# Attention on one Trainium2 core: the output projection cut into two parts, the residual one step later

## The chip, the core and the metric

The kernel runs on 1 core of one Trainium2 chip. The metric is device time in microseconds (us) of one execution, the median of several runs. The engines are TensorE (PE in the rows, its weight loads PEld), VectorE (DVE), ScalarE (ACT), GpSimd (POOL) and SyncE (SP), which issues DMAs.

## What is computed

Thirty-two images are turned into 36 tokens each by a strided convolution and a deformable one, 128 text tokens are looked up in a quantised table, and the 164 tokens of each sample go through one local attention and a two-layer spline network. The change concerns the attention:

```python
def _L0_attn_ref(x, Wq, bq, Wk, bk, Wv, bv, Wo, bo):     # x: 32 x 164 x 192, 12 heads of 16
...
        scores = jnp.einsum('bhqd,bhkd->bhqk', q, k) * SCALE
...
        scores = jnp.where(allowed[None, None], scores, -jnp.inf)     # |query - key| <= 64
        attn = jax.nn.softmax(scores, axis=-1)
        out = jnp.einsum('bhqk,bhkd->bhqd', attn, v)
        out = out.transpose(0, 2, 1, 3).reshape(B, N, D)
        return out @ Wo + bo
...
    h = h + _L0_attn_ref(_layernorm(h, axis=-1), ...)
    h = h + _L0_ffn_ref(_layernorm(h, axis=-1), L0_ffn_w1, L0_ffn_w2)
```

## The kernel before

The program runs three stages one after the other: the tokens, the attention (`attend_phase`) and the spline network. The attention takes the 32 samples in 16 pairs, t = 0 to 15; in a pair it works on sample i = 0 in its first half and on i = 1 in its second half. The work of several samples is in flight at once. While the scores by key of sample a = 2t + i are made and mixed, the scores by query of sample a + 1 are made for their maxima, the output projection of sample a - 2 runs, and the input of the next pair is transposed and projected to queries, keys and values. Each engine has its own instruction list in program order (`pair` in the blocks of TensorE, VectorE and ScalarE), with waits on semaphores between them.

On TensorE a half has four steps, q = 0 to 3. At q = 0 and q = 2 stands `keys_scores` (lines 1364, 1352, 1374, tile `scores_by_key`). Each step has `queries_scores` (lines 1329 and 1352, tile `scores_by_query`), one block of scores whose maximum VectorE takes (`maximum`, line 1021). There is one buffer for these blocks: the block of step q waits until the maximum of step q - 1 has been taken (`pe.wait_ge(maxed, ...)`). Behind the block of q = 0 comes `project_out` (line 1408): six products with 82 x 192 results, each run as two matmuls, so twelve in the trace. In the first half `turn_x` at q = 1 transposes the normalised input of the next pair (line 1294, two groups of four), and the query projections follow at q = 2 (line 1301 on).

On VectorE `residual` (line 1073) adds the projection to the saved input rows, into `attend_h`; ScalarE then issues the store of h. `invert` (line 1059) takes the reciprocals of the softmax sums. These go a long way: ScalarE copies the mixed result out of PSUM (line 1187), SyncE writes its sums to DRAM (line 930) and reads them back in another layout (line 935, tile `deform_rows`), VectorE inverts them, and SyncE writes and spreads the inverses (lines 941, 948). The reciprocal of the previous pair's second sample stands at q = 1 of the first half, ahead of `low_x` (line 1044), which splits the transposed input into high and low parts.

All small results of TensorE (projections, transpositions, mixes) share two PSUM banks, `attend_spare`, in a fixed rotation written out as numbers: even uses take bank 0, odd uses bank 1. A use may start when the one before it in its bank has been emptied:

```python
X, Q, K_, V = (1, 2), (3, 4, 5), (8, 9, 10), (12, 14)
Y, MAX, MIX = (0, 11), (7, 15), (6, 13)
```

`Y` is the output projection. In the first half it is use 0, in bank 0; the next use of that bank is `X[1]` = 2, the second group of transpositions. In the second half it is use 11, in bank 1, and the next use there is the mix, 13. The waits for it are in `claim`; `residual` is what empties a `Y`.

Of the kernel before, what the change touches and what calls it, by code (L numbers as in the profile page):

```python
# [814 lines left out]
def attend_phase(nc, c, front, a, vis_scr, txt_scr, h_scr, w_raw, w1_in, total_scr, rec_scr):  # L815
# [14 lines left out]
    with ExitStack() as stack:  # L830
# [35 lines left out]
        filled = [sem(f"spare_filled{i}") for i in range(2)]  # L866
# [133 lines left out]
        def _(dve):  # L1000
# [78 lines left out]
            def pair(tt, u, first=False, more=True, more2=True):  # L1079

                t = 2 * tt + u
                last = isinstance(t, int) and t == PAIRS - 1
                spline = isinstance(t, int) and t == PAIRS - 2
                v = 1 - u
                splits = SPLIT0 + SPLITS * t
                for i in range(2):
                    nxt = 2 * t + i + 1
                    if not first:
                        weigh(t - 1, i)
                    if i == 1:  # L1090
                        invert(t, 0)
                    if i == 1 and more2:
                        norm_in(tt + 1, u)
                    if i == 1 and spline:
                        front.norm_in(nc, dve, 0)
                    for q in range(4):
                        if q == 3 and i == 1 and more2:
                            norm_out(tt + 1, u, use(t, X[1]))
                        if i == 0 or more:
                            maximum(nxt, q)  # L1100
                        if q == 0 and not first:
                            residual(tt - 1 if u == 0 else tt, v, i, use(t, (Y_LAST if last else Y)[i]))
                        if q == 1:
                            if i == 0 and not first:
                                invert(t - 1, 1)
                            if i == 0 and more:
                                for j in range(2):
                                    low_x(t + 1, j, use(t, X[j]))
                        if q == 2 and i == 0 and more:
                            low_q(v, 0, use(t, Q[0]), splits + 1)  # L1110
                            low_q(v, 1, use(t, Q[1]), splits + 2)
                    if i == 0 or more:
                        double(nxt)
                    if i == 1 and spline:
                        front.norm_out(nc, dve, 0, True)
                    if i == 0 and more:
                        low_q(v, 2, use(t, Q[2]), splits + 3)
                    if i == 0 or more:
                        low_max(use(t, MAX[i]), splits + (8 if i == 1 else 4 if more else 1))
                    if i == 0 and more:  # L1120
                        for g in range(HG):
                            low_k(v, g, use(t, K_[g]), splits + 5 + g)
# [146 lines left out]
        def _(pe):  # L1269
# [130 lines left out]
                if c == 1:  # L1400
                    last.then_inc(filled[bank], 1)

            def project_out(a, i, at):
                bank = claim(at)
                pe.wait_ge(weighed, a + 1)
                for n in range(2):
                    for g in range(HG):
                        last = nc.tensor.matmul(xb[0:ROWS, bank, n * D:(n + 1) * D],
                                                oT[i][:, g, n * ROWS:(n + 1) * ROWS],
                                                wo[:, g, :], start=(g == 0), stop=(g == HG - 1))  # L1410
                last.then_inc(filled[bank], 1)

            def finish(t, a, u):

# [9 lines left out]
            def pair(tt, u, first=False, more=True):  # L1424
                t = 2 * tt + u
                v = 1 - u
                for i in range(2):
# [6 lines left out]
                    for q in range(4):  # L1434
# [6 lines left out]
                            keep_going(18, xb[:, claim(use(t, X[0])), 0:HG * P])  # L1441
                        if nxt:
                            queries_scores(a + 1, w, 1 - i, q)
                        if q == 0 and not first:
                            project_out(a - 2, i, use(t, Y[i]))
                        if q == 1 and i == 0 and more:
                            for j in range(2):
                                turn_x(t + 1, j, use(t, X[j]))
# [632 lines left out]
```

## Time and profile before

| what | us |
|---|---|
| median of 3 runs | 2440.65 |
| lowest, highest run | 2412.9, 2459.31 |
| the profiled execution | 2409.67 |
| its span, first to last instruction | 2408.0 |
| TensorE busy in it | 2288.0 (95%) |
| VectorE, ScalarE, GpSimd busy | 1877.4, 1397.2, 249.9 |

The profile is of one execution, and its times are counted from the start of its span. The mean granted clock of TensorE over the span is 0.977 of full speed; the clock has two levels, 2.4 GHz (1.00 in the rows) and 1.2 GHz (0.50). The attention lies between about 335 and 850 us. TensorE's busy time is modelled: matmuls overlap, so the start of the next group tells more than the length of one. A number in brackets at the end of a row is idle time of the engine ahead of it and what ended it.

### The profile page before, as it was taken

How to read it: one execution, taken by the hardware profiler on the slowest of the kernel's cores; microseconds unless marked ns; L12 is line 12 of the kernel's file. 1: busy time of each engine (PE TensorE's matmuls, PEld its weight loads, DVE VectorE, ACT ScalarE, POOL GpSimd, SP SyncE). 2: the span in 40 equal slices, each digit the busy share in tenths (PEclk: the TensorE clock that was granted, in tenths of full speed). 3: DMA queues.
4: the chain of work that ended last, by engine and by line, in shares of the span. 5: the costliest groups of instructions: out<-in, count | busy, mean ns of one | idle time of the engine just before them, and what ended most of it. 6: DMA issues, size and time to landing. Idle time of an engine off the chain costs nothing.

```text
span 2408.0 us, 48738 instructions
## 1 busy us (share of the span) xinstructions
PE 2288.0 (95%) x19971; PEld 2141.5 (89%) x19971; DVE 1877.4 (78%) x2364; ACT 1397.2 (58%) x1391; POOL 249.9 (10%) x133
## 2 busy tenths in 40 slices
PE   6699989999999889999999999989999999999999
PEld 5366877777777789999999999989999999999999
DVE  7699756666666487766766767689999999999995
ACT  5489213444444554435435344588888888888881
POOL 7622000000000021211211111000000000000000
PEclk9799998999999899999999999999999999999999
DMA  6655241111111100000000000210000000000000
GB/s 204 186 148 154 61 152 34 47 46 45 46 46 47 36 22 27 20 15 27 20 25 18 19 27 24 91 59 23 25 22 22 23 23 23 23 23 23 23 19 10
DMA packets 99326, 115.82 MB, mean 48 GB/s; under 512 B 15271, under 2 KB 90551, under 8 KB 98487
## 3 DMA queue, kind: packets, MB, share of 16 engines
q1 hardware_dynamic: 79087, 89.38, 12.3%
q10 hardware_dynamic: 16520, 14.34, 2.0%
q0 software_dynamic: 3616, 10.54, 1.7%
q8 instruction: 87, 1.43, 0.2%
q14 instruction: 16, 0.13, 0.0%
HBM read 83.36 MB, written 30.86 MB: 47 GB/s over the span
## 4 chain that ended last, share of the span: by engine, by line
PE 64%; issue 0%; DVE 0%
PE spline_acc L1915 27%; PE spline_acc L1888 10%; PE spline_acc L1887 10%; PE spline_acc L1889 9%; PE spline_acc L1909 5%; PE spline_acc L1911 2%; PE spline_xT L764 0%; DVE spline_f L1664 0%; DVE spline_weights_low L1647 0%; DVE spline_x L1734 0%; DVE spline_x L1737 0%
## 5 line engine op out<-in xcount | busy, mean ns | idle before, releaser
L1915 PE MATMUL spline_acc<-spline_weights,spline_f 128*128 128x192 f32 x3936 | 672.1, 328 | 0.0
L1915 PEld LDWEIGHTS spline_acc<-spline_weights,spline_f 128*128 128x128 f32 x3936 | 637.3, 190 | 0.0
L1888 PE MATMUL spline_acc<-spline_f,spline_weights_high 128*128 128x328 f32 x1536 | 482.7, 314 | 0.0
L1887 PE MATMUL spline_acc<-spline_f,spline_weights_high 128*128 128x328 f32 x1536 | 480.1, 313 | 2.5 <-DVE spline_weights_low L1647 2.5
L1889 PE MATMUL spline_acc<-spline_f,spline_weights_low 128*128 128x328 f32 x1536 | 476.6, 310 | 0.0
L1887 PEld LDWEIGHTS spline_acc<-spline_f,spline_weights_high 128*128 128x128 f32 x1536 | 290.1, 189 | 2.8 <-DVE spline_weights_low L1647 2.8
L1888 PEld LDWEIGHTS spline_acc<-spline_f,spline_weights_high 128*128 128x128 f32 x1536 | 289.2, 188 | 0.0
L1889 PEld LDWEIGHTS spline_acc<-spline_f,spline_weights_low 128*128 128x128 f32 x1536 | 289.0, 188 | 0.0
L1909 PE MATMUL spline_acc<-spline_weights_split,spline_f_high 128*128 128x384 f32 x656 | 218.2, 389 | 8.2 <-issue 8.2
L1664 DVE SCALAR_TENSOR_TENSOR spline_f<-spline_front 128x984 fp32r<-128x984 f32 x128 | 145.5, 1177 | 100.3 <-PE spline_acc L1889 94.9
L1021 DVE TENSOR_REDUCE attend_max<-scores_by_query 82x6 f32<-82x876 f32 x128 | 136.3, 1065 | 51.8 <-PE scores_by_query L1352 51.0
L1817 ACT ACTIVATE spline_hid<-spline_acc 128x328 f32<-128x328 f32 x64 | 28.2, 445 | 243.5 <-PE spline_acc L1889 243.5
L1911 PE MATMUL spline_acc<-spline_weights_split,spline_f_low 128*128 128x192 f32 x656 | 164.6, 251 | 0.0
L1194 ACT ACTIVATE attend_probs<-scores_by_key 82x1752 f32<-82x1752 f32 x64 | 104.3, 1630 | 92.3 <-PE scores_by_key L1374 92.3
L1664 DVE SCALAR_TENSOR_TENSOR spline_f<-spline_n,spline_a 128x984 fp32r<-128x984 f32 x64 | 75.6, 1181 | 99.6 <-PE spline_acc L1889 98.8
L1675 DVE SCALAR_TENSOR_TENSOR spline_f<-spline_front 128x1536 f32<-128x1536 f32 x84 | 146.9, 1749 | 0.0
L1675 DVE SCALAR_TENSOR_TENSOR spline_f<-spline_n,spline_b 128x1536 f32<-128x1536 f32 x80 | 140.0, 1749 | 0.0
L1909 PEld LDWEIGHTS spline_acc<-spline_weights_split,spline_f_high 128*128 128x128 f32 x656 | 124.0, 189 | 8.5 <-issue 8.5
L1911 PEld LDWEIGHTS spline_acc<-spline_weights_split,spline_f_low 128*128 128x128 f32 x656 | 125.7, 192 | 0.0
L574 ACT ACTIVATE spline_front<-spline_front,pixel_neg 120x576 f32<-120x576 f32 x160 | 109.7, 763 | 13.3 <-DMA spline_front<-pos_scr 13.3
L1782 ACT ACTIVATE spline_s<-spline_xn,spline_offset 128x512 f32<-128x512 f32 x160 | 101.9, 707 | 7.9 <-DMA spline_xn<-hid_scr 6.4
L1329 PEld LDWEIGHTS scores_by_query<-attend_k,attend_q 32*82 32x82 f32 x1536 | 67.9, 151 | 40.3 <-DVE attend_max L1021 25.2
(229 smaller groups left out, 4262.4 us busy)
## 6 DMA issues: line engine op xcount, KB each, us to landing
spline_front<-pos_scr SPq DMA_DIRECT2D x32, 540.0 KB, 4.3
hid_scr<-spline_hid SPq DMA_DIRECT2D x64, 164.0 KB, 1.8
spline_xn<-hid_scr SPq DMA_DIRECT2D x41, 256.0 KB, 3.1
attend_spread<-rec_scr SPq DMA_DIRECT2D x128, 61.5 KB, 2.2
pix_scr<-spline_front SPq DMA_DIRECT2D x32, 225.0 KB, 3.3
spline_weights_raw<-w SPq DMA_DIRECT2D x1, 6144.0 KB, 21.7
spline_weights<-w SPq DMA_DIRECT2D x4, 1536.0 KB, 6.1
spline_x<-h_scr SPq DMA_DIRECT2D x41, 96.0 KB, 1.9
```

The costliest lines, as they stand in the source:

```text
L574: nc.scalar.activation(dy[u][0:PIXC, part, :].rearrange("p (k n) -> p k n", k=TAPS), p[:, 0], ACT.Abs, bias=neg[0:PIXC, part:part + 1])
L1021: nc.vector.tensor_reduce(mx[0:ROWS, n, 2 * h:2 * h + 2, 0:HG], sc[0:ROWS, :, 0:SW].rearrange("p j (g n) -> p j g n", n=SPAN), AX_X, ALU.m ...
L1194: nc.scalar.activation(prT[0:ROWS, c, :, FROM[c]:FROM[c] + SPAN].rearrange("p (j g) n -> p j g n", j=4), tp[0:ROWS, :, 0:SW].rearrange("p ...
L1664: nc.vector.scalar_tensor_tensor(f[j % RING][:, part * HC:(part + 1) * HC], n_[u][:, cols], MAGIC + i, v[:, cols], ALU.is_equal, ALU.mult) ...
L1675: nc.vector.scalar_tensor_tensor(dst[:], n, MAGIC + i, v, ALU.is_equal, ALU.mult).then_inc(f_ready, 1)
L1782: nc.scalar.activation(dst[:, r * HID:(r + 1) * HID].rearrange("p (c n) -> p c n", c=CH), x2[u], ACT.Identity, bias=bias2[:, r:r + 1], sca ...
L1887: nc.tensor.matmul(z, high, x_high, start=start, stop=False)
L1888: nc.tensor.matmul(z, high, x_low, start=False, stop=False)
L1889: last = nc.tensor.matmul(z, low, x_high, start=False, stop=stop)
L1909: nc.tensor.matmul(acc2[:, u, 0:2 * D], f_high[i][:, cols], w2_split[:, i, r].rearrange("p s o -> p (s o)"), start=start, stop=False)
L1911: last = nc.tensor.matmul(z, f_low[i][:, cols], w2_split[:, i, r, 0, :], start=False, stop=False)
L1915: last = nc.tensor.matmul(z, f_rest[i][:, cols], w2[:, i, r, :], start=False, stop=stop)
```

## The change

`project_out` takes the halves of its work as an argument. It is called at q = 0 with the first half of the six products and at q = 1 with the second half, so that six matmuls stand behind the first block of scores and six behind the second. VectorE's `residual` moves from q = 0 to q = 1, behind the maximum of q = 1 and, in the first half of a pair, behind `invert`. `finish`, the end of the last pair, still calls the whole projection.

```diff
 # VectorE, pair()
                         if i == 0 or more:
                             maximum(nxt, q)
-                        if q == 0 and not first:
-                            residual(tt - 1 if u == 0 else tt, v, i, use(t, (Y_LAST if last else Y)[i]))
                         if q == 1:
                             if i == 0 and not first:
                                 invert(t - 1, 1)
+                            if not first:
+                                residual(tt - 1 if u == 0 else tt, v, i, use(t, (Y_LAST if last else Y)[i]))
                             if i == 0 and more:
                                 for j in range(2):
                                     low_x(t + 1, j, use(t, X[j]))
 # TensorE
-            def project_out(a, i, at):
-                bank = claim(at)
-                pe.wait_ge(weighed, a + 1)
-                for n in range(2):
+            def project_out(a, i, at, halves=(0, 1)):
+                bank = at[0]
+                if halves[0] == 0:
+                    claim(at)
+                    pe.wait_ge(weighed, a + 1)
+                for n in halves:
                     for g in range(HG):
                         last = nc.tensor.matmul(xb[0:ROWS, bank, n * D:(n + 1) * D],
                                                 oT[i][:, g, n * ROWS:(n + 1) * ROWS],
                                                 wo[:, g, :], start=(g == 0), stop=(g == HG - 1))
-                last.then_inc(filled[bank], 1)
+                if halves[-1] == 1:
+                    last.then_inc(filled[bank], 1)
 # TensorE, pair()
-                        if q == 0 and not first:
-                            project_out(a - 2, i, use(t, Y[i]))
+                        if q < 2 and not first:
+                            project_out(a - 2, i, use(t, Y[i]), (q,))
                         if q == 1 and i == 0 and more:
                             for j in range(2):
                                 turn_x(t + 1, j, use(t, X[j]))
```

The order on TensorE in the first half of a pair, from the output projection to the transpositions, before (`spare_emptied0` and `spare_emptied1` are the semaphores of the two banks, `attend_maxed` that of the maxima):

```order
L1408 MATMUL attend_spare<-attend_wo,attend_oT 82x192 [waits attend_weighed,spare_emptied0]
L1408 MATMUL attend_spare<-attend_wo,attend_oT 82x192 x5
L1329 MATMUL scores_by_query<-attend_k_0,attend_q_0 82x146 [waits attend_maxed]
L1329 MATMUL scores_by_query<-attend_k_0,attend_q_0 82x146 x11
L1352 MATMUL scores_by_query<-window_mask_r,window_piece_r 82x3x32 x4
L1352 MATMUL scores_by_query<-window_mask_r,window_piece_r 82x3x2x18 x2
L1294 MATMUL attend_spare<-identity_all,attend_xn 128x82 [waits attend_xn_ready,spare_emptied1]
L1294 MATMUL attend_spare<-identity_all,attend_xn 128x82 x3
L1294 MATMUL attend_spare<-identity_all,attend_xn 64x82 [waits spare_emptied0]
```

The same place now (the products carry line 1410):

```order
L1410 MATMUL attend_spare<-attend_wo,attend_oT 82x192 [waits attend_weighed,spare_emptied0]
L1410 MATMUL attend_spare<-attend_wo,attend_oT 82x192 x2
L1329 MATMUL scores_by_query<-attend_k_0,attend_q_0 82x146 [waits attend_maxed]
L1329 MATMUL scores_by_query<-attend_k_0,attend_q_0 82x146 x11
L1352 MATMUL scores_by_query<-window_mask_r,window_piece_r 82x3x32 x4
L1352 MATMUL scores_by_query<-window_mask_r,window_piece_r 82x3x2x18 x2
L1410 MATMUL attend_spare<-attend_wo,attend_oT 82x192 x3
L1294 MATMUL attend_spare<-identity_all,attend_xn 128x82 [waits attend_xn_ready,spare_emptied1]
L1294 MATMUL attend_spare<-identity_all,attend_xn 128x82 x3
L1294 MATMUL attend_spare<-identity_all,attend_xn 64x82 [waits spare_emptied0]
```

Three of the six products have moved behind the second block of scores, next to the transpositions; the wait of the second group for bank 0 stands in both.

The order on VectorE in the first half of a pair, from the weighing of sample a - 2 to the split of the transposed input, before and now (the semaphore `attend_total_in1` counts the sums that have come back from DRAM, `spare_filled0` the filled uses of bank 0):

```order
 L1064 TENSOR_TENSOR attend_oT<-attend_mixed,attend_spread 128x492 [waits attend_spread_in0]
-L1021 TENSOR_REDUCE attend_max<-scores_by_query 82x2x3 [waits attend_by_query]
+L1021 TENSOR_REDUCE attend_max<-scores_by_query 82x2x3 [waits attend_by_query] x2
+L1059 RECIPROCAL attend_rec<-deform_rows 48x41 [waits attend_total_in1]
 L1073 TENSOR_TENSOR attend_h<-attend_spare,attend_resid 82x384 [waits attend_resid_in0,spare_filled0]
-L1021 TENSOR_REDUCE attend_max<-scores_by_query 82x2x3 [waits spare_emptied0,attend_by_query]
-L1059 RECIPROCAL attend_rec<-deform_rows 48x41 [waits attend_total_in1]
-L1044 TENSOR_TENSOR attend_x_low<-attend_spare,attend_x_high 128x328 [waits attend_x_high]
+L1044 TENSOR_TENSOR attend_x_low<-attend_spare,attend_x_high 128x328 [waits spare_emptied0,attend_x_high]
 L1044 TENSOR_TENSOR attend_x_rest<-attend_spare,attend_x_rest 64x328 [waits attend_x_high]
```

The addition of the residual (line 1073), which stood between the first and the second maximum, now stands behind the second maximum and behind the reciprocal with its wait.

## Rows read from the trace of the kernel before

**Rows 1.** Stretches of equal length: each engine's busy us, PE clock, DMA share, GB/s.

```profile
core 0: us, PE busy (x) PEld busy (x) DVE busy (x) ACT busy (x) POOL busy (x), PEclk, DMA share, GB/s
...
500.00:550.00 50.00, 46.99 (x866) 39.86 (x864) 31.42 (x70) 19.55 (x29) 2.01 (x2) 0.90 0.17 47
550.00:600.00 50.00, 45.92 (x857) 38.89 (x855) 34.09 (x78) 21.34 (x31) 2.01 (x2) 1.00 0.17 47
```

**Rows 2.** Who waited for whom, 400 to 800: us in total, times, longest.

```profile
PE scores_by_query L1329 <- DVE attend_max L1021: 11.8, 26, 0.9
...
PE attend_spare L1301 <- DVE attend_x_rest L1044: 4.0, 4, 1.2
```

**Rows 3.** Order in time, TensorE, first half of one pair: start, us, work.

```profile
633.58 2.18 PE L1408 MATMUL attend_spare<-attend_wo,attend_oT 128*82 128x192 f32 x12
635.69 0.67 PE L1329 MATMUL scores_by_query<-attend_k,attend_q 32*82 32x146 f32 x12
...
636.48 0.79 PE L1294 MATMUL attend_spare<-identity_all,attend_xn 82*128 82x82 f32 x8
637.20 0.67 PE L1364 MATMUL scores_by_key<-attend_q,attend_k 32*82 32x146 f32 x24
...
639.13 0.39 PE L1301 MATMUL attend_spare<-attend_x_high,attend_wq_high 128*128 128x328 f32 x1 [0.19 <-issue]
```

**Rows 4.** The same stretch on VectorE.

```profile
633.69 1.07 DVE L1021 TENSOR_REDUCE attend_max<-scores_by_query 82x6 f32<-82x876 f32 x1 [0.60 <-PE scores_by_query L1352]
636.00 0.55 DVE L1073 TENSOR_TENSOR attend_h<-attend_spare,attend_resid 82x384 f32<-82x384 f32 x1 [1.24 <-PE attend_spare L1408]
636.77 1.07 DVE L1021 TENSOR_REDUCE attend_max<-scores_by_query 82x6 f32<-82x876 f32 x1 [0.22 <-PE scores_by_query L1352]
637.76 0.40 DVE L1059 RECIPROCAL attend_rec<-deform_rows 48x41 f32<-48x41 f32 x1
638.08 0.43 DVE L1044 TENSOR_TENSOR attend_x_low<-attend_spare,attend_x_high 128x328 fp32r<-128x328 f32 x1
```

**Rows 5.** Line 935: issue at 633.7, at 663.3, and 500 to 800; then 660 to 670.

```profile
L935 SPq DMA_DIRECT2D deform_rows<-total_scr x1: 308/308/308, 633.7 to 633.7; - x1
...
DMA to landing us min/median/max: 3.0/3.0/3.0
...
DMA to landing us min/median/max: 4.6/4.6/4.6
...
DMA to landing us min/median/max: 1.5/1.9/4.8
...
667.93 0.41 DVE L1059 RECIPROCAL attend_rec<-deform_rows 48x41 f32<-48x41 f32 x1 [0.87 <-DMA deform_rows<-total_scr]
...
669.31 0.39 PE L1301 MATMUL attend_spare<-attend_x_high,attend_wq_high 128*128 128x328 f32 x1 [1.15 <-DVE attend_x_rest L1044]
```

**Rows 6.** Order in time, second half of the same pair, TensorE and VectorE.

```profile
650.14 2.18 PE L1408 MATMUL attend_spare<-attend_wo,attend_oT 128*82 128x192 f32 x12
652.93 0.66 PE L1329 MATMUL scores_by_query<-attend_k,attend_q 32*82 32x146 f32 x12 [0.61 <-DVE attend_max L1021]
...
654.96 0.66 PE L1329 MATMUL scores_by_query<-attend_k,attend_q 32*82 32x146 f32 x12 [0.27 <-DVE attend_max L1021]
...
651.81 1.07 DVE L1021 TENSOR_REDUCE attend_max<-scores_by_query 82x6 f32<-82x876 f32 x1
```

**Rows 7.** TensorE in pair 0, the clock behind two places, and three transposition starts.

```profile
379.37 0.66 PE L1329 MATMUL scores_by_query<-attend_k,attend_q 32*82 32x146 f32 x12 [2.12 <-DVE attend_max L1021]
...
380.00:384.00 4.00, 4.00 (x81) 3.90 (x76) 2.01 (x2) 1.63 (x1) 0.00 (x0) 0.50 0.24 78
534.00:536.00 2.00, 2.00 (x22) 1.65 (x24) 1.86 (x7) 0.68 (x2) 0.00 (x0) 0.50 0.21 67
...
514.32 0.79 PE L1294 MATMUL attend_spare<-identity_all,attend_xn 82*128 82x82 f32 x8
...
547.60 0.57 PE L1294 MATMUL attend_spare<-identity_all,attend_xn 82*128 82x82 f32 x5
...
576.86 0.79 PE L1294 MATMUL attend_spare<-identity_all,attend_xn 82*128 82x82 f32 x8
```

## The prediction

> **What bounds the kernel now.** I read the stretches of equal length first. In 400 to 800 us, where the attention repeats, TensorE is busy for 46 of every 50 us, VectorE for 34 and ScalarE for 21 [rows 1]: the reader is to see that whatever makes TensorE wait there lengthens the program. Seven of the eight stretches of 50 us read a granted clock of 1.00; the one from 500 reads 0.90. Second, the view of waits: TensorE's first score product behind a maximum waits for VectorE 26 times in this part, 11.8 us in all, and the first query projection 4 times [rows 2]. Third, the order in time of one pair of samples. A pair takes 576.86 - 547.60 = 29.26 us [rows 7], from one transposition of the next pair's input to the next.
>
> In the first half of a pair (sample i = 0) twelve output-projection matmuls begin at 633.58 and the next block of scores at 635.69, so the twelve take 2.11 us, with no wait behind them [rows 3]. Under them runs VectorE's maximum, 633.69 to 634.76 [rows 4]: the projection is the cover of that maximum. In the second half the cover is too short: the maximum starts at 651.81, late behind the next pair's statistics, ends at 652.88, and TensorE, done with the projection at 652.32, waits 0.61 us; 0.27 us more is waited at 654.96 for the maximum of the second block [rows 6].
>
> **The change, part by part.** It adds and removes no matmul and no DMA. It cuts the twelve into 6 + 6 (2.11 / 2 = 1.05 us each) and puts VectorE's addition of the residual behind the second maximum; in the first half it then also stands behind the reciprocal, which waits for the sums that come back from DRAM. Twenty-eight half pairs are touched by both edits on a loaded path (pairs 1 to 14). In pair 15 the edits touch the first half alone, without transpositions or query projections behind it; I count nothing for it, between -0.3 (the second maximum's 0.27 us wait of [rows 6] falls away) and +0.8 (the second half's price below).
>
> *Second half.* The six behind the first scores end at 650.14 + 1.05 = 651.19. The maximum still ends at 652.88, so the second scores still start at 652.93: the wait grows from 0.61 to 1.7 us. They take 0.79 us (636.48 - 635.69 in [rows 3]), to 653.72; the other six run to 654.77; the key scores take 0.94 us, to 655.71, where the third scores start. Before they started at 654.96. The second maximum, from about 653.84 to 654.9, is over in time, so the 0.27 us wait goes. Loss 655.71 - 654.96 = 0.75 us a pair. The residual ends near 655.6, ahead of the third maximum (656.6). Behind it on ScalarE is the store of h, whose issue waits for it, and then the second exponential; the mix that needs that comes only after the fourth scores, so I count nothing, and 0.3 us a pair if that cover were gone (one issue on that queue).
>
> *First half.* The six end at 634.63, the maximum at 634.76; the second scores start at 634.83 and end at 635.62, 0.86 us early. The other six end at 636.68, four transpositions at 637.04 (0.36, half of the 0.72 of [rows 3]). The next four write the PSUM bank that the projection has filled, so they wait until the residual has emptied it. Before, the residual was over at 636.55 and nobody waited. Now it starts behind the reciprocal. The second maximum, starting 1.08 us after its scores as in [rows 3, 4], runs 635.91 to 636.97; the reciprocal takes 0.32 to its successor, the residual 0.55, and 0.07 passes to TensorE. With sums that are there, the transpositions go on at 637.8; else at the landing + 0.97 us. From there 0.36 us remain of them, then 1.93 us to the first query projection (637.20 to 639.13, [rows 3]). So that projection starts at the later of 640.1 and the landing + 3.26 us. Before it started at the later of 639.13 and the landing + 1.41 us (667.9 to 669.31, [rows 5]).
>
> In the pair of [rows 3] the sums land at 633.7 + 3.0 = 636.7: +1.0 us. In the next one at 663.3 + 4.6 = 667.9: 3.26 - 1.41 = +1.85 us [rows 5]. These are the two ends; 1.5 and 4.8 us are the least and the greatest landing [rows 5]. Of the fourteen issues that matter here eleven land 3.2 to 4.8 us behind (the row of 4.6 is one of them), so I take 1.6 us for a pair: nearer to the upper end.
>
> Waits together: 14 x (0.75 + 1.6) = 33 us, between 14 x (0.75 + 0.2) = 13 (the residual never late, and only the 0.2 us that the six push past the first maximum) and 14 x (0.75 + 0.3 + 1.85) = 41.
>
> *The clock.* A wait can cost more than itself. In pair 0, where no projection stands behind the first scores, TensorE waited 2.12 us, and the stretch right behind it runs at 0.50, the lower of the two levels. At 534 the clock fell too, behind the second half's waits of 0.61 and 0.27 with only narrow score products between them; that pair took 547.60 - 514.32 = 33.28 us [rows 7], 4.0 more than its neighbour. Of the other second halves in the eight stretches none fell, so these waits stand just at the edge. The changed kernel has about 1.7 us without work in the second half and, in the first, 637.04 to 637.8 or 638.9: 0.8 to 1.8 us. For a late landing that makes two gaps a pair near pair 0's 2.12 us. How often they tip the clock no row can say: between never and once in each of 14 pairs, 0 to 56 us. I take half, 7 x 4.0 = 28, less the 4 that the profiled execution already has: +24 us.
>
> The row says that the clock fell behind gaps of 0.61 and 0.27 us with work in between. The Trainium skill (TensorE: Matmul & The Clock Gate, "Part 1: The HAM clock gate") has the slow level come after a monitor window that was idle; by that none of these gaps need cost anything beyond itself and the sum would be +33 us. The fall at 534 [rows 7] speaks against it here.
>
> **Sum.** 33 + 24 = +57 us. Against the profiled execution, 2408.0 us of span and 2409.67 with what lies around it, that is 2466.7. The median of the three runs, 2440.65, is 31 us above that execution; the change adds to either alike, so on the median's scale 2440.65 + 57 = 2498 us, +2.3%.
>
> **Rivals.**
> *Waits alone, the clock holds.* For it: one fall in eight stretches, and the 1.15 us wait before 669.31 [rows 5] brought none. Against it: pair 0 and 534. 33 - 0 = +33: 2474 us. This is also what the skill's rule named above would give.
> *The residual is not late.* If the changed timing lets the sums land ahead of the second maximum, the first half costs 0.2 and the second 0.75: +13, 2454 us. For it: the 1.5 us landing in the slow pair [rows 5]. Against it: twelve of fourteen took 3.0 us or more.
> *The split feeds the clock (faster).* Place: the second half's stretch of narrow score products behind the projection, where the clock fell at 534. Six full-height matmuls now stand inside it. If the falls come from such stretches and not from idle time, the change removes them, at 4.0 us each; it wins from the fourth fall a run on, 13 / 4.0, if the residual is also on time. If all 31 us between the median and the profiled execution were such falls: 2440.65 - 31 + 13 = 2423 us, 0.7% faster. Against it: the wait beside those six matmuls grows to 1.7 us.
>
> **How the numbers follow.** Forecast (waits and falls) 0.55, waits alone 0.27, residual on time 0.11, clock fed 0.07. Range: below, the case of the residual on time, 2455. Above, waits at 41 us and a fall in 12 of the 14 pairs, 2440.65 + 41 + 48 = 2530. About 2% is what a measurement of this kernel can tell from no change; that line is 2489, inside the forecast's own range. Of 0.55 I put 0.44 over it, and 0.06 of the waits-alone case: slower 0.50. Faster by over 2% needs falls that the profile does not have: 0.02. Within 2%: 0.48.
>
> **What would show it.** Right: the pair grows from 29.26 to 31.5 us or so where the clock stays at 1.00; the second four transpositions show a wait for the residual (VectorE line 1073), and the residual stands behind a reciprocal that waits for its DMA; the second half's second scores wait 1.7 us for the maximum and the third scores not at all; more stretches below a clock of 1.00. Wrong: transpositions without a wait (the landing was early), pairs at 29 to 30 us, or a clock of 1.00 from 400 to 800 us, which would leave +33 or less. A clock that falls in most pairs would put the time above 2500.

## The result, and the profile after

| | before | changed |
|---|---|---|
| median | 2430.66 (10 runs) | 2517.64 (10 runs) |
| lowest, highest | 2412.9, 2460.73 | 2460.97, 2545.02 |
| profiled execution, its span | 2409.67, 2408.0 | 2468.51, 2466.8 |
| mean granted clock over that span | 0.977 | 0.956 |

The changed kernel is slower: ratio 1.0212, 95% interval 1.0139 to 1.0284, which leaves open whether by more or less than 2%. The ratio leaves out runs more than 1.5% above the fastest of their kernel, here seven of the changed kernel's ten and those with its lowest clocks, so it understates a loss that comes with a low clock; the two medians differ by 87 us, 3.6%. In the changed kernel a run's time follows its clock, from 2460.97 us at a mean clock of 0.959 to 2545.02 at 0.923.

First the stretches of equal length, with columns as in [rows 1]:

```profile
500.00:550.00 50.00, 44.49 (x772) 37.27 (x764) 29.73 (x71) 17.91 (x25) 2.01 (x2) 0.87 0.15 44
550.00:600.00 50.00, 46.04 (x658) 38.98 (x656) 24.52 (x50) 16.36 (x24) 1.00 (x1) 0.70 0.13 33
600.00:650.00 50.00, 45.51 (x698) 38.11 (x696) 28.50 (x65) 19.17 (x29) 1.26 (x2) 0.84 0.12 35
650.00:700.00 50.00, 45.04 (x878) 38.31 (x878) 32.31 (x67) 21.09 (x30) 1.75 (x2) 1.00 0.18 48
```

Where [rows 1] read 0.90 and 1.00, the clock is now 0.87 and 0.70. Read the counts beside it: TensorE is as busy as before, 46.04 of 50 us, with 658 matmuls where it had 857. It is the same engine at half its rate for part of the stretch.

Who waited for whom, 400 to 800 us, as in [rows 2]:

```profile
PE scores_by_query L1329 <- DVE attend_max L1021: 19.2, 12, 1.9
PE attend_spare L1294 <- DVE attend_h L1073: 11.4, 12, 3.0
```

The short waits for a maximum (26 times, 11.8 us) are now 12 long ones, and a wait that was not there at all has come: the transpositions wait for the residual. Over the whole run:

```profile
PE attend_spare L1294 <- DVE attend_h L1073: 15.1, 14, 3.1
```

Now one first half at full clock, TensorE, then VectorE, and the start of the next pair's transpositions; they answer to [rows 3] and [rows 4]:

```profile
630.64 1.20 PE L1410 MATMUL attend_spare<-attend_wo,attend_oT 128*82 128x192 f32 x6
631.88 0.67 PE L1329 MATMUL scores_by_query<-attend_k,attend_q 32*82 32x146 f32 x12
...
632.67 1.20 PE L1410 MATMUL attend_spare<-attend_wo,attend_oT 128*82 128x192 f32 x6
633.72 0.45 PE L1294 MATMUL attend_spare<-identity_all,attend_xn 82*128 82x82 f32 x4
634.83 0.44 PE L1294 MATMUL attend_spare<-identity_all,attend_xn 82*64 82x82 f32 x4 [0.66 <-DVE attend_h L1073]
...
636.88 0.42 PE L1301 MATMUL attend_spare<-attend_x_high,attend_wq_high 128*128 128x328 f32 x1
...
664.44 0.45 PE L1294 MATMUL attend_spare<-identity_all,attend_xn 82*128 82x82 f32 x4
```

```profile
632.79 1.07 DVE L1021 TENSOR_REDUCE attend_max<-scores_by_query 82x6 f32<-82x876 f32 x1 [0.96 <-PE scores_by_query L1352]
633.77 0.40 DVE L1059 RECIPROCAL attend_rec<-deform_rows 48x41 f32<-48x41 f32 x1
634.12 0.55 DVE L1073 TENSOR_TENSOR attend_h<-attend_spare,attend_resid 82x384 f32<-82x384 f32 x1
```

The pair takes 664.44 - 633.72 = 30.72 us, 1.46 more than the 29.26 of [rows 7]. The residual stands behind the reciprocal as foretold, and the second four transpositions wait 0.66 us for it. From the start of the projection to the first query projection it is 636.88 - 630.64 = 6.24 us, where [rows 3] had 639.13 - 633.58 = 5.55. But the reciprocal has no bracket: the sums were there, because their DMA landed as the maximum ended.

```profile
L935 SPq DMA_DIRECT2D deform_rows<-total_scr x1: 308/308/308, 630.7 to 630.7; - x1
...
DMA to landing us min/median/max: 3.0/3.0/3.0
```

The second half of the same pair, TensorE and then VectorE, against [rows 6]:

```profile
647.91 1.20 PE L1410 MATMUL attend_spare<-attend_wo,attend_oT 128*82 128x192 f32 x6
650.73 0.67 PE L1329 MATMUL scores_by_query<-attend_k,attend_q 32*82 32x146 f32 x12 [1.61 <-DVE attend_max L1021]
...
653.60 0.60 PE L1329 MATMUL scores_by_query<-attend_k,attend_q 32*82 32x146 f32 x12
...
649.61 1.07 DVE L1021 TENSOR_REDUCE attend_max<-scores_by_query 82x6 f32<-82x876 f32 x1
```

The wait has grown from 0.61 to 1.61 us, and the third scores' 0.27 is gone. Last, what the clock does: TensorE in four places and four stretches.

```profile
517.69 0.45 PE L1294 MATMUL attend_spare<-identity_all,attend_xn 82*128 82x82 f32 x4
...
535.18 0.66 PE L1329 MATMUL scores_by_query<-attend_k,attend_q 32*82 32x146 f32 x12 [1.59 <-DVE attend_max L1021]
...
557.51 0.76 PE L1294 MATMUL attend_spare<-identity_all,attend_xn 82*128 82x82 f32 x4
...
790.63 0.73 PE L1294 MATMUL attend_spare<-identity_all,attend_xn 82*64 82x82 f32 x4 [2.97 <-DVE attend_h L1073]
...
537.00:578.00 41.00, 40.29 (x448) 33.72 (x450) 15.51 (x31) 11.40 (x18) 0.00 (x0) 0.50 0.10 27
578.00:598.00 20.00, 16.75 (x338) 14.18 (x334) 13.53 (x33) 7.01 (x8) 1.00 (x1) 0.99 0.19 52
598.00:616.00 18.00, 17.69 (x190) 14.96 (x192) 6.29 (x12) 5.95 (x11) 0.00 (x0) 0.53 0.06 18
616.00:650.00 34.00, 29.82 (x578) 25.10 (x570) 22.97 (x56) 14.54 (x20) 1.26 (x2) 1.00 0.16 43
```

A wait of 1.59 us ends at 535.18; from 537 the clock is at 0.50 for 41 us, with TensorE busy in 40.29 of them. The length from 517.69 to 557.51 is 39.8 us.

**Where the time went.** From the first transpositions of the first pair's input to those of the sixteenth lie 15 lengths of a pair: 448.3 us before, 503.1 now, +54.8. Eight of the new pairs are near 30.7 us. Five are long: 37.6, 39.8, 38.1, 38.1 and 40.3, together 40 us over 5 x 30.7; before there was one such, the 33.28 of [rows 7], 4 us over (the second length, which holds the second half of pair 0, is over 33 us in both kernels). Thirteen of the lengths hold both waits: 13 x 1.46 = 19 us. Three of the five long ones also hold a first-half wait of 1.17, 1.59 or 2.97 us in place of 0.66, 4 us more, for a late landing. That leaves the clock some 40 - 4 - 4 = 32 us (an estimate: in a long pair the two can't be told apart to the microsecond). Four falls make the five long lengths; the one of 41 us reaches over two. Ahead of that part the two executions differ by -11 us, behind it by +15; there the last pair with a transposition has a first-half wait of 3.1 us with a fall of 7 us at it, and in its second half another fall:

```profile
849.81 0.66 PE L1329 MATMUL scores_by_query<-attend_k,attend_q 32*82 32x146 f32 x12 [1.53 <-DVE attend_max L1021]
...
851.00:899.00 48.00, 43.97 (x558) 35.66 (x557) 14.16 (x28) 19.18 (x21) 0.39 (x1) 0.50 0.11 30
```

### The profile page after: what moved, and what is told of

The parts are those of the page before. It is cut to its first block, busy times and chain, and to the rows that moved or that the text cites. A ratio compares the mean times of both kernels' runs of the same rounds, so it can differ in the third digit from the quotient of the medians.

```text
span 2466.8 us, 48738 instructions
## 1 busy us (share of the span) xinstructions
PE 2341.2 (95%) x19971; PEld 2181.5 (88%) x19971; DVE 1880.4 (76%) x2364; ACT 1397.8 (57%) x1391; POOL 229.7 (9%) x133
## 4 chain that ended last, share of the span: by engine, by line
PE 62%; issue 0%; DVE 0%
PE spline_acc L1918 26%; PE spline_acc L1891 9%; PE spline_acc L1890 9%; PE spline_acc L1892 9%; PE spline_acc L1912 5%; PE spline_acc L1914 2%; PE spline_xT L764 0%; DVE spline_f L1667 0%; DVE spline_weights_low L1650 0%; DVE spline_x L1737 0%; DVE spline_x L1740 0%
## 5 line engine op out<-in xcount | busy, mean ns | idle before, releaser
L1820 ACT ACTIVATE spline_hid<-spline_acc 128x328 f32<-128x328 f32 x64 | 28.2, 445 | 242.7 <-PE spline_acc L1892 242.7
L1329 PEld LDWEIGHTS scores_by_query<-attend_k,attend_q 32*82 32x82 f32 x1536 | 75.6, 166 | 49.4 <-DVE attend_max L1021 36.8
L1329 PE MATMUL scores_by_query<-attend_k,attend_q 32*82 32x146 f32 x1536 | 91.9, 257 | 28.1 <-DVE attend_max L1021 26.9
```

The source lines that it names most:

```text
L1329: nc.tensor.matmul(sc[0:ROWS, j, g * SPAN:(g + 1) * SPAN], q1[u][r, g, i * TOK + n * ROWS:i * TOK + (n + 1) * ROWS], k[r, g, i * TOK + FRO ...
```

## The experiments

The theory to test: the change costs two waits a pair, and those waits cost more again through the clock. Rivals: the waits alone; or the six products behind the second scores cost by themselves, wherever VectorE stands. All runs at a glance; "before" is the kernel before on the same chip, "pair" is the middle length of those pairs that saw no low clock (only three in e1 and one in e2), and the clock is that of the row for 400 to 800 us of each run's profile (before: 29.26 us and 0.99; changed: 30.7 and 0.89).

| run | median (lowest to highest) | before | ratio, 95% interval | pair | clock |
|---|---|---|---|---|---|
| e1_split_first | 2487.0 (2452.6 to 2507.6) | 2425.76 | 1.0181, 1.0088 to 1.0275 | 29.9 | 0.81 |
| e2_split_second | 2486.4 (2485.0 to 2497.6) | 2425.76 | 1.0286, 1.0224 to 1.0348 | 30.0 | 0.82 |
| e3_residual_ahead | 2471.6 (2457.9 to 2497.9) | 2425.76 | 1.0187, 1.0104 to 1.0270 | 30.7 | 0.93 |
| e4_fill | 2458.4 (2442.6 to 2464.6) | 2425.76 | 1.0133, 1.0067 to 1.0199 | 31.7 | 0.96 |
| e5_norm_later | 2548.0 (2535.4 to 2552.7) | 2426.28 | 1.0490, 1.0435 to 1.0546 | none | 0.77 |
| e6_before_norm_later | 2465.9 (2446.9 to 2474.5) | 2426.28 | 1.0181, 1.0131 to 1.0231 | 29.3 | 0.89 |
| e8_fill_residual_ahead | 2425.5 (2412.8 to 2439.6) | 2426.28 | 1.0009, 0.9972 to 1.0046 | 30.7 | 1.00 |
| e9_split_second_norm_later | 2495.9 (2482.5 to 2504.5) | 2426.28 | 1.0292, 1.0230 to 1.0353 | 28.9 | 0.80 |
| e7_inverse_later | 2450.13 (2434.91 to 2462.14) | 2419.44 | 1.0097, 1.0054 to 1.0139 | 29.2 | 0.89 |
| e10_before_fill | 2419.77 (2404.01 to 2441.09) | 2419.44 | 0.9986, 0.9942 to 1.0029 | 29.2 | 0.92 |
| e11_second_inverse_later | 2419.6 (2403.09 to 2428.98) | 2419.44 | 0.9978, 0.9945 to 1.0012 | 28.3 | 0.97 |
| e12_second_fill | 2423.38 (2414.75 to 2436.91) | 2425.15 | 1.0030, 0.9997 to 1.0063 | 30.0 | 1.00 |

**Each half alone: e1_split_first, e2_split_second.** The projection is cut in one half of a pair only, and the residual stands as before in the other.

```diff
-                        if q < 2 and not first:
+                        if q < 2 and not first and i == 0:        # e1; i == 1 in e2
                             project_out(a - 2, i, use(t, Y[i]), (q,))
+                        if q == 0 and not first and i != 0:       # e1; i != 1 in e2
+                            project_out(a - 2, i, use(t, Y[i]))
```

> The projection is cut in the first half of a pair alone; the second half is as in the kernel before. My account (waits of about 1.4 us a pair at full clock, and slow-clock spells set off above all by the second half's 1.6 us wait): a full-clock pair of 29.26 + 0.6 = 29.9 us, the wait ahead of the second four transpositions stays at 0.66 us, few slow spells, the time 5 to 25 us over the kernel before. Rival (the late residual of the first half is what costs): nearly the whole loss stays, 60 us or more over the kernel before.

> The projection is cut in the second half alone; the first half is as in the kernel before. My account: a full-clock pair of 29.26 + 0.84 = 30.1 us, the second scores of the second half wait 1.6 us, slow-clock spells of 10 us and more behind some of these waits, the time 30 to 60 us over the kernel before. Rival (late residual): full-clock pairs as here, but hardly a slow spell, 12 to 15 us over it.

At full clock the parts add up, as far as so few pairs tell: 29.9 - 29.26 = 0.6 and 30.0 - 29.26 = 0.7 make about the whole change's 1.46. The times don't: by the ratios each half alone loses about as much as both together. So the length of the waits is not what most of the time is made of. The low clock was far more than I had given the first half alone; its 61 us by the medians are what the rival in e1's expectation foretold (the profile of e1 is of the second longest of its four runs, 2496.89 us). In both profiles nearly every fall stands right behind a wait: in e2 the second half's 1.6 us; in e1 the transpositions' wait of 1.6 to 2.9 us, but also the old 0.65 and 0.27 us of the second half, which the kernel before has too.

**The first half's long waits: e3_residual_ahead.** The residual is put ahead of the reciprocal, so that a late landing no longer holds it.

```diff
                         if q == 1:
+                            if not first:
+                                residual(...)
                             if i == 0 and not first:
                                 invert(t - 1, 1)
-                            if not first:
-                                residual(...)
```

> The changed kernel with the residual of the first half ahead of the reciprocal, so that it no longer waits for the sums from DRAM. My account: the wait ahead of the second four transpositions is set by the projection's end alone, about 0.5 us in every pair, the waits of 1.2 to 3.1 us are gone; a full-clock pair of 30.5 us; the spells that start in the first half go, those of the second half stay: 10 to 30 us faster than the changed kernel. Rival (the reciprocal's wait matters in no pair): no difference from the changed kernel beyond 10 us.

The view of waits, 400 to 800 us, and that stretch:

```profile
PE attend_spare L1294 <- DVE attend_h L1073: 7.8, 13, 0.7
...
400.00:800.00 400.00, 360.07 (x6328) 303.28 (x6326) 242.91 (x524) 159.04 (x234) 12.03 (x12) 0.93 0.16 42
```

The longest wait of the transpositions falls from 3.0 to 0.7 us, and the pair at full clock does not move. From pair 1 on no fall stands beside the first half any more; three stand behind the second half's wait. The clock rises from 0.89 to 0.93. The median falls to 2471.6, but by the ratio, 1.0187, the run is not told apart from the changed kernel's 1.0212.

**Work in the second half's wait: e4_fill, and both cures together: e8_fill_residual_ahead.** 24 products that nothing reads stand in the wait ahead of the second scores; in the other kernel 13, with the residual ahead of the reciprocal.

```diff
                             project_out(a - 2, i, use(t, Y[i]), (q,))
+                            if q == 0 and i == 1:
+                                fill(24, use(t, Y[1])[0])     # 13 in e8
```

> The changed kernel with 24 extra matmuls (128 x 128 by 128 columns, into 128 columns of the projection's bank that nobody reads) behind the first six products of the second half, where TensorE otherwise waits 1.6 us for the maximum. My account: the full-clock pair stays at 30.7 us, since the extra work fits the wait, and the slow spells that start in the second half are gone: 20 to 45 us faster than the changed kernel. Rival (the waits alone make the loss, the spells are chance): no gain, or slower by the extra work.

> The changed kernel with the residual ahead of the reciprocal and 13 extra matmuls in the second half's wait. 24 of them took 2.93 us, so 13 take 1.6 us and fit. My account: full-clock pair 30.7 us as in the changed kernel, waits for the reciprocal's sums gone, hardly a slow spell in pairs 2 to 14: about 14 x 1.45 = 20 us over the kernel before, the loss that is left when the clock holds. Rival (the spells come from anything that stretches the pair): spells as often as in the changed kernel, 50 us over the kernel before.

TensorE in the second half of e8, then its stretch from 400 to 800 us:

```profile
630.07 1.20 PE L1416 MATMUL attend_spare<-attend_wo,attend_oT 128*82 128x192 f32 x6
630.98 1.70 PE L1290 MATMUL attend_spare<-attend_wk_high,attend_wq_high 128*128 128x128 f32 x13
632.89 0.66 PE L1335 MATMUL scores_by_query<-attend_k,attend_q 32*82 32x146 f32 x12 [0.21 <-DVE attend_max L1021]
...
400.00:800.00 400.00, 373.79 (x6898) 320.43 (x6899) 256.68 (x559) 168.22 (x247) 13.04 (x13) 1.00 0.17 45
```

These two runs decide between the theory and its first rival. In e4 the fill is too long and the pair a full microsecond longer than in the changed kernel, and yet no fall stands behind the second half, and the runs are shorter: 2442.6 to 2464.6 us, where the changed kernel's shortest took 2460.97 (the intervals of the two ratios overlap). e8 differs from e3 in the thirteen products alone. The scores start no earlier than there, the pair is 30.7 us in both, and the ratio goes from 1.0187 (1.0104 to 1.0270) to 1.0009 (0.9972 to 1.0046), the clock from 0.93 to 1.00: useless work where TensorE would have waited anyway takes away the loss. I had expected 20 us to be left. The waits are still there, and runs at like clocks show them: e8 took 2436.54 and 2438.78 us at 0.973, before 2418.64 and 2426.28 at 0.972. But the clock of e8 is higher, 0.979 in the middle of its ten runs against 0.969 in the thirteen of before beside them, and that makes up for it.

**Moving the wait's cause: e5_norm_later, e6_before_norm_later, e9_split_second_norm_later.** The statistics of the layer norm, which delay the second half's first maximum, go behind it: in the changed kernel, in the kernel before, and with the cut in the second half only.

```diff
-                    if i == 1 and more2:
-                        norm_in(tt + 1, u)
...
                             maximum(nxt, q)
+                        if q == 0 and i == 1 and more2:
+                            norm_in(tt + 1, u)
```

> The changed kernel with VectorE's statistics of the next pair behind the first maximum of the second half, where the projection's other half and the key scores can cover them. My account (the 1.6 us wait comes from a maximum that starts late, and the spells of slow clock start beside it): that wait falls to 0.3 us or less, the full-clock pair from 30.7 to about 29.4 us, fewer spells, 30 to 60 us faster than the changed kernel, within 15 us of the kernel before. Rival (the cut itself costs, whatever VectorE does): pair stays at 30.5 us or more and the spells stay.

> The kernel before with the same move of the statistics, the projection whole. My account: the 0.6 us wait ahead of the second scores goes, the third scores wait longer (0.7 to 0.8 us) for the second maximum, which now stands behind statistics and residual; full-clock pair 29.0 to 29.1 us, 0 to 5 us faster than the kernel before apart from the spells. Rival (the statistics are in nobody's way): pair at 29.26 us.

> The projection cut in the second half alone, with the statistics moved behind the first maximum; the first half is as in the kernel before. My account: the second half has neither the 1.6 us wait nor the 0.27 us one, and gains 0.6 us on the kernel before: full-clock pair about 28.6 us, 8 to 10 us faster than the kernel before, more if spells go. Rival (the cut itself costs): pair 29.3 us or more, no gain.

What I expected of these three fell. VectorE and TensorE in one first half of e5:

```profile
570.39 0.41 DVE L1059 RECIPROCAL attend_rec<-deform_rows 48x41 f32<-48x41 f32 x1 [3.77 <-DMA deform_rows<-total_scr]
570.72 0.54 DVE L1073 TENSOR_TENSOR attend_h<-attend_spare,attend_resid 82x384 f32<-82x384 f32 x1
...
571.41 0.72 PE L1294 MATMUL attend_spare<-identity_all,attend_xn 82*64 82x82 f32 x4 [4.47 <-DVE attend_h L1073]
```

The second half's wait is gone, but the half is shorter now, the sums are asked for earlier relative to ScalarE's other DMAs, and the reciprocal waits 3.77 us for them (that the other DMAs delay them was not tried). In e9 the residual is out of the way and `low_x` is next in line: the query projections wait for it 10 times, 23.8 us in all. In e6 the 0.61 us goes and 0.8 to 1.2 comes ahead of the third scores, with falls beside it. Its waits and its stretch, 400 to 800 us:

```profile
PE scores_by_query L1329 <- DVE attend_max L1021: 11.5, 12, 1.2
...
400.00:800.00 400.00, 374.50 (x6457) 317.25 (x6455) 245.94 (x532) 161.40 (x241) 12.03 (x12) 0.89 0.16 42
```

The waits for a maximum add up to what they did before the move (11.8 us) and the pair at full clock is the same, 29.3 us; yet the kernel is 1.8% slower, with the clock at 0.89 in place of 0.99 (over whole runs 0.947 to 0.960, against 0.961 to 0.974). The waits have not grown in sum; the loss is the clock's. Three times a wait was moved, not removed, and three times the kernel was slower.

**The reciprocal out of the way: e7_inverse_later, e11_second_inverse_later.** As e5 and as e9, with `invert` moved from q = 1 to q = 2, behind `low_q`.

```diff
                         if q == 1:
-                            if i == 0 and not first:
-                                invert(t - 1, 1)
...
                             low_q(v, 1, use(t, Q[1]), splits + 2)
+                        if q == 2 and i == 0 and not first:
+                            invert(t - 1, 1)
```

> The changed kernel with the layer norm's statistics behind the first maximum of the second half, and the reciprocal of the second sums two steps later on VectorE, behind the query projections' low parts, so that neither the second scores nor the residual wait for something slow. If the loss comes from the two waits of 0.7 and 1.6 us of a pair and from what the clock does beside them: the wait ahead of the second scores falls to 0.3 us or less, the wait ahead of the transpositions stays at about 0.65, the pair at full clock comes to 29.3 to 29.9 us, the time at the low clock within the attention to under 60 us, and the time to 2410 to 2440 us. If the loss comes from the six products that now stand behind the second scores, whatever VectorE does: the pair stays at 30.5 us or more and the time at 2470 or more. If the reciprocal is late at its new place too, weigh and the products behind it wait, and a wait of 1 us or more shows there instead.

> The output projection in two parts in the second half only, the norm's statistics behind the first maximum there, and the reciprocal two steps later. If waits and clock are the cause: with the second half's wait gone and the reciprocal out of the way of the low parts, no wait of a pair is over 1 us, the pair at full clock comes to 28.3 to 28.9 us, the time at the low clock within the attention is under 60 us, and the time is 10 to 25 us below the kernel before, 2400 to 2418. If cutting the projection costs by itself: the pair is 29.3 us or more and the time no better than 2426. If other waits call the low clock as before: the pair at full clock is as said, but over 100 us are at the low clock and the time is 2460 or more.

With the second half's wait cured the cut itself costs nothing: in e7, which keeps the transpositions' 0.7 us, the pair at full clock is 29.2 us, as before the change, and in e11, which has no such wait either, 28.3, a microsecond less. The second rival falls with that. The times still miss what I expected, by 10 us in e7 and by 2 in e11: the reciprocal is now late for what comes next, as the last sentence of e7's expectation had it. The waits of e11, 400 to 800 us:

```profile
PE attend_spare L1412 <- DVE attend_oT L1064: 7.9, 6, 2.3
...
PE scores_by_query L1331 <- DVE attend_max L1021: 4.0, 4, 2.0
```

The output projection waits for the weighting, which needs the spread inverses. Where such a wait is 0.96 us or longer the pair is over 30 us. So e11 is no faster than before by the measurement (0.9978, 0.9945 to 1.0012).

**Filling in the kernel before: e10_before_fill, and in e11: e12_second_fill.** Five products stand in the 0.61 us wait of the kernel before; nine and eight in e11's two waits.

```diff
                 for n in range(2):
+                    if i == 1 and n == 1:
+                        fill(5, bank)                         # e10
...
                             project_out(a - 2, i, use(t, Y[i]), (q,))
+                            if q == 0:
+                                fill(9, use(t, Y[1])[0])      # e12
...
                     claim(at)
+                    if i == 0:
+                        fill(8, bank)                         # e12
                     pe.wait_ge(weighed, a + 1)
```

> The kernel before with 5 products that nothing reads put within the second half's output projection, 0.6 us of work in the place of the 0.61 us wait ahead of the second scores. The output is unchanged. If TensorE's clock falls beside such waits in the kernel before too: the time at the low clock within the attention falls from 24 us (one profile) towards the 17 us of pair 1 alone, the clock over all is 0.975 or more in most runs, and the time is 5 to 15 us below the kernel before. If only the length of the work counts: the pair stays at 29.3 us or grows by up to 0.3 us, and the time is within 5 us of the kernel before.

> The projection cut in the second half only, the norm's statistics and the reciprocal later, as in the run before, and products that nothing reads in the two waits that are left there: 9 between the first six products and the second scores, 1.1 us by the 0.12 us that one took, and 8 ahead of the wait for the weighted sums in front of the first half's projection. The output is unchanged. If the low-clock time of the run before stood beside those two waits: the 31 us at the low clock that it had over the 17 of pair 1 fall to 10 or less, the pair at full clock stays at 28.3 to 28.8 us, and the time is 10 to 20 us below the kernel before, a ratio of 0.992 to 0.996. If the time lost there is what the sums' way and the weighting need, whatever the clock does: the ratio stays at 0.998 and the pair at full clock where it was. If the products come in the way of the scores: the pair at full clock is 29.3 us or more and the time no better than before.

e10 changes nothing that can be measured: 0.9986. In its profile the clock fell four times all the same, beside query projections that waited up to 3.2 us for `low_x` behind a late reciprocal. So the 0.61 us wait is not what makes the runs of before differ, or not alone. In e12 the clock holds but for the second length, around pair 0's second half, and the kernel is no faster: its pair is 30.0 us, because seven of e11's pairs, 28.2 to 29.0 us long, had little or no wait to fill, and there seventeen products of some 0.12 us are plain extra work. In these runs a fill paid where the wait stood in every pair, as in e8. (The 17 us at the low clock that the expectations of e10 and e12 give to pair 1, by their count the second length, are 13.7 us in the profile of the kernel before and 27 in that of e11.)

## Why the prediction came out as it did

- *The direction and the place.* Right: both new waits are where it put them, and the path (residual behind reciprocal behind DMA, bank 0 held) is the one in the trace.
- *The second half.* Forecast: a wait of 1.7 us, the third scores' wait gone, 0.75 a pair. Measured: 1.61, gone, and 0.7 by the one pair of e2 at full clock.
- *The first half.* Forecast 1.6 us, between ends of 1.0 and 1.85; measured 0.6 to 0.7 in a quiet pair (e1; 6.24 - 5.55 in the rows above). This term was mis-sized, and a quiet pair lies below both ends. I took the landings of the kernel before, eleven of fourteen of them 3.2 to 4.8 us behind their issue, as if they did not depend on the change. In the changed kernel the quiet pairs have 1.8 to 3.0, and the reciprocal found its sums there; four of the fourteen land later (3.3 to 5.4 us), with waits of 1.17 to 3.14 us. And for sums that are there the forecast's 1.0 was too much too: the 0.19 us ahead of the first query projection in [rows 3], which I had carried along, is gone. The fourteen first-half waits are 15.1 us, 1.08 each, so the late ones add 6 us to 14 x 1.46 = 20. The waits together are some 26 us, not 33.
- *The clock.* Forecast 7 falls at 4.0 us, less 4: +24 us. Measured in the 15 lengths: four falls in five long pairs, 8 us over each, less 4 for their longer waits and 4 for the kernel before: some +32, and more behind them. Fewer, but dearer: the price of 4.0 was taken from one stretch of 10 us [rows 7], while most of the new ones last 17 to 48 us.
- *The sum.* +57 against the profiled execution, 2466.7 us; it measured 2468.51. That they agree so closely is luck: two misses of opposite sign, -7 in the waits and +8 in the clock, and what lies outside the pairs. By the ratio the loss is 2.1%, 51 us on 2430.66 (34 to 69), by the medians 87, against the +57 of the forecast. The median, 2517.64, lies 20 us above the forecast's 2498, inside its range.
- *The rivals.* Waits alone (+33): out by e8, where the waits are there and the loss is not, and by e6, where the waits are as before and the loss is there. Residual not late (+13): true of most pairs' sums, and its 13 us were near the 20 of the quiet pairs, but the clock fell all the same. Split feeds the clock: out by e2, where the six products stand in that stretch and the clock is 0.82.
- *The rule of the skill.* The prediction weighed the Trainium skill's rule (TensorE: Matmul & The Clock Gate, "Part 1: The HAM clock gate") that the slow level follows a window that was idle, by which no such wait costs more than itself. The stretch at 0.50 behind a wait of 1.59 us, and e6 and e8, speak against that reading. The same page has another section, "A second HAM failure mode: psum-queue depth-cycling", which tells of a kernel in which frequent short idling between groups of matmuls made the clock swing; the runs here agree with that one (0.82 in e2, with a wait of 1.6 us in every pair), and I should have weighed it.

What stays open: most pairs with the same waits of 0.66 and 1.61 us kept their clock (the pair of 633.72 did), and no run here tells which of them loses it. In e1 three falls stand behind the second half's old waits of 0.65 and 0.27 us, where the kernel before has one: so the length of a wait does not decide it alone. The length of the pair is not the answer either, as e3 and e8 (30.7 us) and the kernel before and e6 (29.3 us) differ in their clocks at the same length; where in time the waits fall was not varied by itself. Nor was it tried to take the sums' way through DRAM out, which sets the late landings.

## What to carry to other kernels

Price a new wait on TensorE twice: by its length, and by what the clock does after it. Here the second was the larger (some 32 us against 26), and a stretch at the low clock outlasted by far the wait ahead of it. Before splitting work that covers another engine's latency, look at which half keeps the cover, and at what the moved instruction now stands behind, above all a wait for a DMA. To tell idle time from its effect on the clock, put useless work in the gap: if the critical work starts no earlier, the kernel is faster and the granted clock is higher, it was the clock.

## What the runs showed of the hardware that was not expected

- In the changed kernel waits of 1.5 to 3.1 us went with 7 to 48 us at 0.50, in the longest of which within the pairs TensorE had hardly an idle moment (busy 40.29 of 41 us from 537). The low clock began between 0.7 us ahead of such a wait's end (the 2.97 us wait) and 2.1 us behind it (the wait that ends at 535.18).
- The sums' way, from SyncE's write to DRAM (line 930) to the landing of the read (line 935), is not a constant. Where ScalarE issued its store of h 6.7 us ahead it took 5.6 to 7.7 us (kernel before, twelve pairs; 3.3 in the last); 5.3 us ahead, 4.3 to 6.6 us in nine pairs of the changed kernel and 8.0 and 8.2 in two; 4.6 to 4.9 us ahead, 8.5 to 9.8 us (e7, e11); and 3.2 to 3.4 us in most cases where the store lay 9.5 us back or more (4.8 at most). In e10, with the store 6.4 to 6.8 us ahead, it took 4.0 to 9.7 us, so the distance alone does not set it. The Trainium skill (DMA: Bandwidth & Descriptors, "Issuing engines are not separate DMA queues") has transfers of all issuing engines run on the same DMA engines and interleave, which fits; that this is the cause was not tried.
